# Self output as three products of split operands, its set taking a turn among the split buffers

### What is the reference?

```python
def reference(x, ctx, mask, Wq, Wk, Wv, Wo, pos_bias, ln_w, w_q, w_k, w_v, w_out, weight, bias, lora_A, lora_B, starts):
    x = x + _L0_attn_ref(_layernorm(x), Wq, Wk, Wv, Wo)          # 32 heads of 16, 8 kv heads, rope, causal
    x = x + _L0_xattn_ref(_layernorm(x), ctx, mask, pos_bias, ln_w, w_q, w_k, w_v, w_out)
    x = x + _L0_ffn_ref(_layernorm(x), weight, bias, lora_A, lora_B, starts)   # 512 -> 512, with LoRA
    return x

# the self output, in _L0_attn_ref; Wo is 512 x 512, out is 128 x 512 on each core
out = ctx.reshape(b, H, t, DH).transpose(0, 2, 1, 3).reshape(b, t, E)
return out @ Wo.T

# in _L0_xattn_ref: 32 heads of 128, so w_q, w_k, w_v are 4096 x 512 and w_out is 512 x 4096
x = _rmsnorm(hidden_states, ln_weight)
h_k = (key_value_states @ w_k.T).reshape(b, lk, H, DH)
h_v = (key_value_states @ w_v.T).reshape(b, lk, H, DH)
```

### What was edited?

The self output's weights join the sets that are split, between V 3 and V 4. Its normalised rows (soT) are split too: a high part on ScalarE, a low part on VectorE. The product becomes three float32r products of four matmuls each. V 4's high part moves on ScalarE behind the copy of K 6; on VectorE the low parts of V 4 move behind the self output's rows and low parts, with the two mask operations and the residual add still after them. GpSimd makes the self output's low parts before those of V 4. The ring buffer of the self output is free once its low parts are made, and no longer when its product is done. From V 4 on, each set uses the next of the three pairs of split buffers.

```diff
--- before.py
+++ after.py
@@ -51,7 +51,7 @@
 for _g in range(GROUPS):
     LOADS = LOADS + [("O", _g)] + [("Q", _g + 4)] * (_g + 4 < GROUPS)
 
-SPLITS = [w for w in LOADS if w[0] in ("V", "O")]
+SPLITS = [w for w in LOADS if w[0] in ("V", "O", "SO")]
 SETS = 3
 RING = 7
 
@@ -128,6 +128,7 @@
         smax = [sb(f"smax{i}", [P, 4], scope=sa) for i in range(4)]
         ssum, srec = sb("ssum", [P, SH], scope=sa), sb("srec", [P, SH], scope=sa)
         rx, rT, soT = (sb(n, [P, D], scope=sa) for n in ("rx", "rT", "soT"))
+        soTH, soTL = sb("soTH", [P, D], F32R, sa), sb("soTL", [P, D], F32R, sa)
         sa.close()
 
         ca = ExitStack()
@@ -167,6 +168,7 @@
         o_rec, o_rx, o_t, o_rt, o_norm, p_so, so_add = (sem(n) for n in (
             "o_recip", "o_recip_wide", "o_recip_transposed", "o_recip_evac", "o_norm", "self_out", "self_added"))
 
+        so_hi, so_lo = sem("self_high"), sem("self_low")
         valid_done, madd_done, bm_done = sem("valid_done"), sem("mask_add"), sem("bias_mask")
         c_s, c_add, c_max, c_exp, c_rec, c_rv, c_norm, c_t, c_pt, c_pv, c_ohi, c_olo, c_out = (sem(n) for n in (
             "c_scores", "c_added", "c_max", "c_exp", "c_recip", "c_recip_valid", "c_norm", "c_transposed", "c_pt_evac",
@@ -243,12 +245,12 @@
             for i, (kind, g) in enumerate(LOADS):
                 if i >= RING:
                     w = LOADS[i - RING]
-                    if w[0] in ("V", "O"):
+                    if w in SPLITS:
                         wait_low(sp, w, 1)
                     elif w[0] in ("K", "Q"):
                         sp.wait_ge(proj_done, PROJ.index(w) + 1)
                     else:
-                        sp.wait_ge({"SQ": p_sq, "SKV": p_skv, "SO": p_so}[w[0]], 1)
+                        sp.wait_ge({"SQ": p_sq, "SKV": p_skv}[w[0]], 1)
                 r, s, _n = slot((kind, g))
                 src = loads[kind]
                 if kind in ("K", "V", "Q", "O"):
@@ -434,8 +436,20 @@
             s_values(1)
             self_turn_sums()
             project("K", 6)
-            pe.wait_ge(o_norm, 1)
-            plain_product(bW[:], ("SO", 0), soT, p_so)
+            H, L = split_of(("SO", 0))
+            pe.wait_ge(so_hi, 1)
+            for e in range(EC):
+                if e % 2 == 0:
+                    wait_high(pe, ("SO", 0), e // 2)
+                mm(bW[:], chunk(soTH, e, P), chunk(H, e), start=e == 0, stop=False)
+            pe.wait_ge(so_lo, 1)
+            for e in range(EC):
+                mm(bW[:], chunk(soTL, e, P), chunk(H, e), start=False, stop=False)
+            for e in range(EC):
+                if e % 2 == 0:
+                    wait_low(pe, ("SO", 0), e // 2)
+                i = mm(bW[:], chunk(soTH, e, P), chunk(L, e), start=False, stop=e == EC - 1)
+            i.then_inc(p_so, 1)
             project("V", 4)
             project("K", 7)
             pe.wait_ge(xn_done, 2)
@@ -583,6 +597,8 @@
                     k, h = SPLITS[j - SETS]
                     if k == "O":
                         act.wait_ge(c_out, h + 1)
+                    elif k == "SO":
+                        act.wait_ge(p_so, 1)
                     else:
                         act.wait_ge(proj_done, PROJ.index((k, h)) + 1)
                 for i in range(2):
@@ -630,10 +646,13 @@
             high("V", 3)
             s_exps(7)
             turned_out("K", 5)
-            high("V", 4)
+            high("SO")
             act.wait_ge(o_t, 1)
             copy(rT[:], bJ[:]).then_inc(o_rt, 1)
+            act.wait_ge(o_norm, 1)
+            copy(soTH[:], soT[:]).then_inc(so_hi, 1)
             turned_out("K", 6)
+            high("V", 4)
             high("V", 5)
             turned_out("K", 7)
             high("V", 6)
@@ -792,10 +811,14 @@
             dve.wait_ge(o_rec, 1)
             v.tensor_copy(blocks(rx[:], SH), srec[:].unsqueeze(2).to_broadcast([P, SH, SD])).then_inc(o_rx, 1)
             values_out(3)
-            lows("V", 4)
             dve.wait_ge(s_pv, BLK)
             dve.wait_ge(o_rt, 1)
             v.tensor_tensor(soT[:], bO[:], rT[:], ALU.mult).then_inc(o_norm, 1)
+            lows("SO")
+            dve.wait_ge(o_norm, 1)
+            dve.wait_ge(so_hi, 1)
+            v.tensor_tensor(soTL[:], soT[:], soTH[:].bitcast(F32), ALU.subtract).then_inc(so_lo, 1)
+            lows("V", 4)
             dve.wait_ge(s_mask, 16)
             v.tensor_reduce(valid[:], mask8[:], AX.X, ALU.max).then_inc(valid_done, 1)
             v.tensor_scalar(madd[:], mask8[:], 1.0, -MASKED, ALU.subtract, ALU.mult).then_inc(madd_done, 1)
@@ -975,8 +998,10 @@
             pool.wait_ge(half_set, 1)
             rsqrt(0)
             g_.memset(lBL[:].bitcast(F32), 0.0).then_inc(l_zero, 1)
-            for g in range(5):
+            for g in range(4):
                 lows("V", g)
+            lows("SO")
+            lows("V", 4)
             rsqrt(1)
             rms_factor()
             for g in range(5, GROUPS):
```

### What does the profiler show before the change?

One profiled execution on the slowest core, in us unless ns is written; L12 is line 12 of the kernel. 1 busy time (PEld: TensorE's weight loads), 2 busy tenths in 40 slices (PEclk: granted clock), 3 DMA queues, 4 the chain that ended last, 5 costly groups with the idle time before them and its releaser, 6 DMA issues.

```text
span 163.9 us, 2868 instructions; the slowest of 8 cores (161.8 to 163.9 us)
## 1 busy us (share of the span) xinstructions
PE 151.7 (93%) x1064; PEld 129.9 (79%) x1064; DVE 100.2 (61%) x164; ACT 75.4 (46%) x195; POOL 77.7 (47%) x69
## 2 busy tenths in 40 slices
PE   0279899999999999999999999999999999999893
PEld 0134799989698967697779999979999997887872
DVE  0401819758854561479940368797576598999543
ACT  3011248966938433209001428927191797691010
POOL 4200005060606060098970051969565699799940
PEclk9999999999999999999999999999999999999999
DMA  5899999999999998499999999999999992000001
GB/s 133 207 312 343 331 337 334 335 327 333 334 279 300 304 339 308 136 228 286 293 330 266 360 321 320 340 328 326 331 332 312 331 270 27 4 0 2 0 0 64
DMA packets 12654, 41.20 MB, mean 251 GB/s; under 512 B 1648, under 2 KB 2032, under 8 KB 12512
## 3 DMA queue, kind: packets, MB, share of 16 engines
q1 hardware_dynamic: 12640, 41.02, 79.9%
HBM read 40.75 MB, written 0.26 MB: 250 GB/s over the span
## 4 chain that ended last, share of the span: by engine, by line
PE 73%; DVE 13%; POOL 6%; DMA 5%; issue 2%; SPq 0%; DVEq 0%
PE bank L327 33%; PE bank L316 6%; DVE WL L234 6%; DMA ring<-in_wSQ 5%; PE bank L454 4%; POOL WL L234 4%; PE bank L287 4%; PE bank L480 3%; PE bank L306 3%; PE bank L493 2%; PE bank L499 2%; PE bank L560 2%; PE bank L496 2%; PE bank L299 2%; PE bank L302 2%
## 5 line engine op out<-in xcount | busy, mean ns | idle before, releaser
L234 POOL TENSOR_TENSOR WL<-ring,WH 128x512 fp32r<-128x512 f32 x32 | 47.8, 1516 | 44.5 <-ACT WH L576 44.5
L234 DVE TENSOR_TENSOR WL<-ring,WH 128x512 fp32r<-128x512 f32 x32 | 33.6, 1076 | 1.5 <-ACT WH L576 1.5
L576 ACT ACTIVATE WH<-ring 128x1024 fp32r<-128x1024 f32 x32 | 31.7, 1049 | 0.0
L327 PEld LDWEIGHTS bank<-cT,ring 128*128 128x128 f32 x256 | 29.3, 192 | 1.0 <-issue 0.8
L327 PE MATMUL bank<-cT,ring 128*128 128x128 f32 x256 | 30.1, 276 | 0.0
L327 PE MATMUL bank<-xT,ring 128*128 128x128 f32 x256 | 29.8, 275 | 0.0
L327 PEld LDWEIGHTS bank<-xT,ring 128*128 128x128 f32 x256 | 29.4, 192 | 0.6 <-DVE V L709 0.3
L969 POOL TENSOR_TENSOR cP<-cP,crec 128x512 f32<-128x512 f32 x8 | 8.7, 1086 | 21.4 <-DVE crec L858 21.3
L576 ACT ACTIVATE KT<-bank 128x512 f32<-128x512 f32 x8 | 4.8, 599 | 20.3 <-PE bank L327 20.1
L604 ACT ACTIVATE sP<-sP,smax 128x128 f32<-128x128 f32 x32 | 12.4, 390 | 2.7 <-DVE smax L721 2.6
L648 ACT ACTIVATE cP<-cP,cmax 128x128 f32<-128x128 f32 x32 | 12.4, 391 | 1.9 <-DVE cmax L850 1.8
(11 more groups left out here) (119 smaller groups left out, 226.4 us busy)
## 6 DMA issues: line engine op xcount, KB each, us to landing
ring<-in_wK SPq DMA_DIRECT2D x16, 512.0 KB, 14.7
ring<-in_wV SPq DMA_DIRECT2D x16, 512.0 KB, 13.2
ring<-in_wQ SPq DMA_DIRECT2D x16, 512.0 KB, 12.5
ring<-in_wO SPq DMA_DIRECT2D x16, 512.0 KB, 15.3
pb<-in_posbias SPq DMA_DIRECT2D x8, 256.0 KB, 13.2
ring<-in_wSQ SPq DMA_DIRECT2D x2, 512.0 KB, 7.9
ring<-in_wSO SPq DMA_DIRECT2D x2, 512.0 KB, 15.0
ffn_w<-in_ffn SPq DMA_DIRECT2D x1, 1024.0 KB, 19.7
```

The lines of the kernel that those rows point to most:

```text
L234: e_.tensor_tensor(chunk(WL[j % SETS], e, n), chunk(r, e, n), chunk(WH[j % SETS], e, n).bitcast(F32), ALU.subtract)\
L327: i = mm(chunk(out, h, P), chunk(r, e)[:, h * P:(h + 1) * P], chunk(rhs, e, P), start=(e, h) == (0, 0), stop=(e, h) == (EC - 1, GH - 1))
L576: return nc.scalar.activation(dst, src, ACT.Copy)
```

### What were the times without the change?

| | |
|---|---|
| time, median of 3 runs | 166.25 us (166.08 to 166.29) |
| profiled execution | 166.35 us; span of the slowest core 163.9 us (all cores 161.8 to 163.9) |
| TensorE busy | 151.7 us (93%) |
| VectorE, ScalarE, GpSimd busy | 100.2, 75.4, 77.7 us |
| DMA | 41.20 MB, mean 251 GB/s |
| granted TensorE clock | 1.0 on core 7, 0.999 to 1.0 on all |
| low part on VectorE, on GpSimd (128x512) | 1076 ns, 1516 ns, mean of 32 each |
| TensorE's waits behind 60 us | 0.4 us for GpSimd's low part, 0.2 us for VectorE's |
| mask operations on VectorE (lines 800, 801) | 0.28 and 0.22 us, from 61.7 us on |

### What did the forecast say?

It took VectorE's chain from the residual add to V 7 as the bound from 67.4 us, TensorE nearly level. Rows 0.8 to 1.6 us later, a little won back, left about +1.0 us: 167.2 us, range 166.1 to 168.0 us.

### Did it help?

The edit cost 1.8% of the run time.

Slower by 1.8%: the ratio to the kernel before is 1.018, interval 1.0147 to 1.0214. It took 169.17, 169.18 and 169.21 us, against 166.27 us before. The other three of its six executions had one or two pairs of cores at a granted clock of 0.83 to 0.90 and took 180 to 188 us; such executions count in no time and no ratio here, and of the first profile (186.46 us), which is one of them, only cores at a clock of 0.99 or 1.00 are read. The page is from a second profile of the same kernel (168.91 us, ratio 1.0187, interval 1.0163 to 1.0211); it is that of a core of 166.1 us at full clock, and not of the slowest of that execution, 166.5 us.

The account below looks back on a forecast made before the run.

Parts of the forecast that it names:

- The product itself: Self output on TensorE: split product takes 2.76 us, as V 3's, against 3.45 us plain, ending about 0.7 us sooner.
- The product's gain lost in a wait: TensorE, done with K 7 by 72.8 us, waits for the late normalised rows and loses the product's gain there.
- The residual add's delay: On VectorE, V 4's low halves (2.9 us) and mask operations (0.5 us) start the add at 69.0 instead of 67.41 us.
- a little is won back, since GpSimd's halves end sooner relative to VectorE's.: V 5 to V 7, following the late VectorE chain, regain a little of the delay; no size given.
- The sum: Normalised rows 0.8 to 1.6 us later, a little won back by V 7; about +1.0 us stays behind 83 us.
- The transfer that starts sooner: The transfer waiting for the self output's slot starts some 3 us sooner and should bring nothing.
- The other side: If V 4's low halves do not delay the residual add, 0.7 us stays gained: 165.6 us; chance of faster 0.13.

### Why the direction was right and the size wrong

The change made the kernel slower by 1.8% (169.2 us against 166.3 us). I had forecast slower, but 167.2 us, at most 168.0 us; about 1.0 us of loss was named, 2.9 us came.

**The main cause, shown.** V 4's high parts had moved behind the copy of K 6 on ScalarE. So V 4's low parts on VectorE came late, beside GpSimd's, and VectorE's order puts them ahead of the residual add, from which a chain leads over the statistics and the normalised rows to V 5, V 6 and V 7. With V 4's high parts alone put back ahead, everything else of the change kept, the kernel took 165.76 us (ratio 0.9983) and the stretch from the start of K 6 to the end of V 7 took 22.3 us in place of 25.7 us (22.9 us in the kernel before). With the move alone, the self output left as one float32 product, it was 25.7 us and a ratio of 1.016.

- **The product itself: right.** I expected 0.7 us less for three float32r products than for the float32 product of 3.45 us. They take 2.81 us where nothing holds them up, and the stretch is then 0.62 us under that of the kernel before.
- **The product's gain lost in a wait: right, but not at the place named.** I had all of it lost in TensorE's wait for the normalised rows. That wait came, 1.6 us, and with the float32 product and the move alone it was 1.4 us, with the stretch the same. So only 0.2 us of the gain was lost there. The rest was lost at V 4's own product, which stood 0.25 us idle for GpSimd's late second low part: K 7 started 9.43 us behind K 6, 9.61 us before the change, and 8.93 us with V 4's high parts early.
- **The residual add's delay: right in kind, and near in size because two errors cancelled in part.** I added the low pair at 2.9 us and the two mask operations at 0.5 us, and put the add 1.6 us later; it came 1.79 us later. The pair was 0.5 us cheaper than that: its first half, which began 0.05 us before GpSimd's, took 0.69 us, and only the second, begun in the middle of a GpSimd operation, took 1.45 us. The mask operations were 0.7 us dearer: 0.20 and 1.04 us of the chain, in place of 0.28 and 0.22 us. I took their price from a place where GpSimd was idle. With both moved into VectorE's idle time the add started 1.24 us sooner and the ratio fell to 1.0094. The Trainium skill has this in SBUF — State Buffer, section "Who interferes with whom": of VectorE's operations a tensor_scalar can enter a mode in which it contends with GpSimd, and whichever comes second is blocked; a tensor_reduce on trn2 never contends. The trace agrees for both: the tensor_scalar took 0.22 us alone and 1.12 us beside GpSimd, ending at 68.71 us when GpSimd's operation had ended at 68.63 us, and the tensor_reduce took 0.28 and 0.27 us. Which mode the tensor_scalar ran in, no trace here shows.
- **The step that failed: "a little is won back, since GpSimd's halves end sooner relative to VectorE's."** The opposite happened. VectorE's low pair for V 5 grew from 1.68 to 2.80 us and passed 1.1 us on to all behind it. It had been short before only because GpSimd, done with V 5, had to wait 0.82 us for V 6's high part. The chain shifted V 5 by 1.7 us, for GpSimd too, while K 7 and ScalarE's high parts of V 6 were not late. GpSimd ran on without a pause, 9.49 us for six operations, and both of VectorE's operations had it beside them. With V 6's high parts held back until VectorE had copied V 4, the pair took 1.69 us, the stretch was 24.6 us on the six cores that stayed at full clock, and the ratio was 1.0125. The same section of the Trainium skill says that a VectorE instruction with two inputs in SBUF contends with a GpSimd instruction that reads SBUF. The trace agrees: a pair of low parts took 1.28 us with GpSimd idle and 2.80 us with GpSimd beside both; a single one took 1.45 us when it began in the middle of a GpSimd operation, and 0.69 us when it began just before one.
- **The sum.** Over the kernel with V 4's high parts early (22.3 us), the changed kernel's 25.7 us hold three terms: mask operations 1.24 us, V 5 pair 1.1 us, and the low pair of V 4 ahead of the add, which is what is left at 23.40 us with the first two taken out, 1.1 us. The gain of the product, 0.62 us, is all that stood against them. The forecast was 1.9 us short. 1.1 us of it is the V 5 pair; 0.7 us is that the sum took about 1.0 us where the rows came 1.7 us later, the upper end of my 0.8 to 1.6 us and a little more. What is left, 0.1 us, lies outside the stretch.
- **The transfer that starts sooner: no effect, right.** It was issued 2.7 us behind the start of K 6 in place of 7.0 us, 4.4 us sooner where I had said some 3 us. TensorE waits for none behind 60 us, before or after.
- **The other side: missed, but it names the remedy.** I gave 165.6 us if V 4's low parts did not hold up the add. They did; where they don't, the kernel takes 165.76 us. That the two times are so near is partly luck: the kernel before took 165.97 us beside it, so the gain in time was 0.2 us, not clear of noise, and not the 0.7 us that I had taken; of the stretch it was 0.62 us.

### What carries over to other kernels?

When a change puts a new item into the order of an engine, list what it pushes back, and follow each pushed item to the first operation that stands behind it in a fixed order on another engine: here one line on ScalarE cost 3.4 us on TensorE, and the faster product had gained 0.6 us. Price each moved operation for where it lands, by who runs beside it: VectorE's prices here differ up to fivefold with GpSimd beside it. A short time in the old trace may rest on another engine's pause; check that the pause survives the shift.

### What did the runs show of the hardware that I had not expected?

A 128x128 operation of 0.22 us can take 1.12 us: in the three kernels in which it stood behind V 4's low parts it ended 0.08 to 0.09 us behind a GpSimd operation of 1.7 us (68.71 and 68.63 us in the changed kernel). I had thought only of the 128x512 pairs.

After the new wait of TensorE some cores were granted half the clock for a moment. Windows of the first profile after, core 2 (columns: stretch, length, busy us of TensorE, weight load, VectorE, ScalarE and GpSimd, granted clock, DMA share, GB/s):

```profile
74.00:75.50 1.50, 0.01 (x1) 0.00 (x0) 1.38 (x1) 1.45 (x3) 1.50 (x3) 1.00 0.91 273
...
77.00:79.00 2.00, 2.00 (x6) 1.54 (x5) 2.00 (x3) 1.43 (x2) 2.00 (x2) 0.50 0.69 252
...
80.50:83.00 2.50, 2.50 (x13) 2.06 (x12) 2.50 (x4) 0.00 (x0) 2.50 (x2) 1.00 1.02 279
```

TensorE sat idle for 1.65 us, and then the granted clock stood at 0.50, the 1.2 GHz level. V 5's product took 4.6 us there (1.62, 1.71 and 1.22 us), against 2.76 us for V 3's. It cost almost nothing here: the stretch of this core is 86.56 - 60.86 = 25.70 us, as long as that of a core at full clock, because VectorE's chain takes as long anyway. Where that chain was made shorter, by one wait more on ScalarE ahead of V 6's high parts, it did cost: 25.49 us on the two cores that fell, 24.62 us on one that didn't.

The length of the wait alone does not decide. With V 6's high parts held all eight cores waited 1.6 us, and two fell; with the self output left in float32 and V 4's move alone all eight waited 1.4 us, and none fell. In the two kernels where the wait was 0.4 us (both with the mask operations moved ahead of V 4's low parts), no core's mean clock was below 0.998. What else decides, no run here shows.
